# When V is written to DRAM and read back: both transfers moved to later points of the slot, with two staging buffers

**Profiler page.** One profiled execution on the slowest core, in us unless ns is written; L12 is line 12 of the kernel. 1 busy time (PEld: TensorE's weight loads), 2 busy tenths in 40 slices (PEclk: granted clock), 3 DMA queues, 4 the chain that ended last, 5 costly groups with the idle time before them and its releaser, 6 DMA issues.

```text
span 1927.9 us, 74238 instructions
## 1 busy us (share of the span) xinstructions
PE 1682.0 (87%) x33124; PEld 1327.2 (69%) x33124; DVE 1325.8 (69%) x1586; ACT 1137.1 (59%) x2212; POOL 1057.6 (55%) x899
## 2 busy tenths in 40 slices
PE   7668998989888899999998899889999989998976
PEld 5357777767677777677777677767777677776763
DVE  3547877767666777777777677767877767766732
ACT  3236675666565665666664665655765665664632
POOL 2346665665555656566665556555666656555500
PEclk8769999999999999999999999999999999999988
DMA  3004444344343443454343443434453433442330
GB/s 108 28 18 111 111 117 108 91 101 109 81 118 95 109 94 91 110 129 106 87 106 84 106 119 98 104 78 107 111 129 87 106 91 84 107 95 77 101 78 22
DMA packets 95437, 183.65 MB, mean 95 GB/s; under 512 B 10024, under 2 KB 29440, under 8 KB 95104
## 3 DMA queue, kind: packets, MB, share of 16 engines
q1 hardware_dynamic: 95120, 178.91, 36.7%
HBM read 126.45 MB, written 52.56 MB: 93 GB/s over the span
## 4 chain that ended last, share of the span: by engine, by line
PE 55%; issue 16%; DVE 11%; ACT 10%; POOL 8%; DMA 0%; POOLq 0%; DVEq 0%; SPq 0%; ACTq 0%
PE ps L817 42%; PE ps L820 13%; ACT sq L433 4%; DVE rotB L683 4%; DVE ssum L715 2%; POOL rotA L345 2%; POOL rotA L326 2%; DVE nrm L689 2%; ACT prob L460 1%; ACT gl L513 1%; POOL wqk L309 1%; DVE gl L752 1%; ACT L508 1%; ACT L515 1%; POOL ln_r L350 1%
## 5 line engine op out<-in xcount | busy, mean ns | idle before, releaser
L326 POOL TENSOR_TENSOR rotA<-rotA,rotB 128x1024 f32<-128x1024 f32 x192 | 457.0, 2380 | 389.0 <-DVE rotB L683 389.0
L345 POOL TENSOR_TENSOR rotA<-rotA,rinv 128x1024 f32<-128x1024 f32 x192 | 365.5, 1904 | 9.8
L817 PE MATMUL ps<-wqk,x_hl 128*128 128x512 f32 x1152 | 342.0, 432 | 23.4 <-DVE rotB L683 21.5
L433 ACT ACTIVATE sq<-ps 128x1024 f32<-128x1024 f32 x192 | 197.2, 1027 | 218.5 <-PE ps L817 218.2
L679 DVE TENSOR_TENSOR rotA<-ps,rot_tab 128x1024 f32<-128x1024 f32 x192 | 234.7, 1222 | 118.8 <-ACT sq L433 118.5
L689 DVE TENSOR_REDUCE nrm<-sq 128x16 f32<-128x1024 f32 x192 | 233.2, 1215 | 81.6 <-ACT sq L433 81.6
L817 PEld LDWEIGHTS ps<-wqk,x_hl 128*128 128x128 f32 x1152 | 210.4, 191 | 103.0 <-issue 40.8
L449 ACT ACTIVATE qT<-ps 128x512 f32<-128x512 f32 x192 | 114.8, 598 | 209.6 <-PE ps L820 209.6
L820 PE MATMUL ps<-mats,rotA 128*128 128x128 f32 x1552 | 212.0, 280 | 27.2 <-ACT kT L450 16.9
L683 DVE TENSOR_TENSOR rotB<-ps,rot_tab 128x1024 f32<-128x1024 f32 x192 | 233.3, 1215 | 0.0
L820 PE MATMUL ps<-mats,prob 128*128 128x128 f32 x1536 | 215.2, 285 | 15.6 <-issue 12.9
(11 more groups left out here) (124 smaller groups left out, 2434.6 us busy)
## 6 DMA issues: line engine op xcount, KB each, us to landing
Vw<-v_keep SPq DMA_DIRECT2D x192, 512.0 KB, 6.7
v_keep<-Vs SPq DMA_DIRECT2D x96, 512.0 KB, 4.7
rot_tab<-in_c_rot SPq DMA_DIRECT2D x48, 128.0 KB, 6.3
w_raw<-in_c_wqk SPq DMA_DIRECT2D x11, 512.0 KB, 4.6
wo<-in_c_wo SPq DMA_DIRECT2D x6, 512.0 KB, 7.8
w_raw<-in_c_wv SPq DMA_DIRECT2D x5, 512.0 KB, 4.2
w<-in_c_w SPq DMA_DIRECT2D x6, 342.0 KB
kT<-in_L_attn_x SPq DMA_DIRECT2D x4, 256.0 KB, 4.6
```

The costliest lines, as they stand in the source:

```text
L326: gp.tensor_tensor(rotA[:, g % 2, h, :], rotA[:, g % 2, h, :], rotB[:, h, :], ALU.add).then_inc(add_done[h], 1)
L345: gp.tensor_tensor(qk, qk, rinv[:, h, :].unsqueeze(2).broadcast_to([P, HEADS, HD]), ALU.mult).then_inc(scaled[h], 1)
L433: ac.activation(sq[:], ps[:, 0:2, :].rearrange("p a n -> p (a n)"), ACT.Square).then_inc(sq_done[h], 1)
L817: return te.matmul(o, lhsT, rhs, start=start, stop=stop, **kw)
```

**Old kernel.**

| | before |
|---|---|
| median of 3 runs | 1925.47 us (1920.12 to 1925.59) |
| the profiled execution, its span | 1929.67 us, 1927.9 us |
| TensorE busy (matmul) | 1682.0 us, 87% |
| VectorE, ScalarE, GpSimd busy | 69%, 59%, 55% |
| chain that ended last | PE 55%, issue 16%, DVE 11%, ACT 10%, POOL 8%, DMA 0% |
| read `Vw<-v_keep`, 192 issues of 512 KB | 6.7 us from issue to landing |
| write `v_keep<-Vs`, 96 issues of 512 KB | 4.7 us from issue to landing |
| queue of data transfers | 178.91 MB, 36.7% of 16 engines |
| queue q8, kind "instruction" | 262 packets, 4.29 MB, 0.9% of 16 engines |

**Computes.**

```python
DIM, DEPTH, HEADS, DIM_HEAD, WINDOW = 128, 6, 16, 64, 32
INNER = HEADS * DIM_HEAD                      # 1024

def local_attention(q, k, v):
    b, h, n, d = q.shape
    w = WINDOW
    nw = n // w
    bq, bk, bv = (t.reshape(b, h, nw, w, d) for t in (q, k, v))
    def look(t):                              # a window sees itself and the one before it
        p = jnp.pad(t, ((0, 0), (0, 0), (1, 0), (0, 0), (0, 0)))
        return jnp.concatenate([p[:, :, :nw], p[:, :, 1:]], axis=3)
    bk2, bv2 = (look(bk), look(bv))
    ...
    sim = jnp.einsum('bhwie,bhwje->bhwij', bq, bk2) * QK_SCALE
    sim = jnp.where(mask, -jnp.finfo(sim.dtype).max, sim)
    attn = jax.nn.softmax(sim, -1)
    out = jnp.einsum('bhwij,bhwje->bhwie', attn, bv2)
    return out.reshape(b, h, n, d)

for i in range(DEPTH):
    x = attn_layer(shift_tokens(x), Wqkv[i], q_scale[i], k_scale[i], Wo[i]) + x
    x = ffn_layer(shift_tokens(x), ln_g[i], ln_b[i], W1[i], b1[i], W2[i], b2[i]) + x
```

**Change tried.**

`Vs` gets a second buffer, used by turns. In `place(g)` the write of tile g is now issued when `av(g-1)` is done, where it was issued as soon as `Vs` was filled. The two reads are issued when the write has landed and `scores(g+1)` are done; they were issued when the write had landed and `av(g-1)` was done. ScalarE fills a buffer of `Vs` when the write of two tiles before has landed.

```diff
-        Vs = sb("Vs", [P, INNER])
+        Vs = sb("Vs", [P, 2, INNER])
...
                 t = g % TILES
                 sp.wait_ge(v_evac, g + 1)
-                sp.dma_start(v_keep[(t + 1) * P:(t + 2) * P], Vs[:]).then_inc(v_kept, 16)
-                sp.wait_ge(v_kept, 16 * (g + 2))
                 if g:
                     sp.wait_ge(av_done, g)
                 else:
                     sp.wait_ge(l4_out, 3 * CHUNKS)
+                sp.dma_start(v_keep[(t + 1) * P:(t + 2) * P], Vs[:, g % 2]).then_inc(v_kept, 16)
+                sp.wait_ge(v_kept, 16 * (g + 2))
+                sp.wait_ge(s_done, min(g + 2, NT))
                 for r in range(2):
                     rows = bass.AP(v_keep.tensor, ((t + 1) * P - WIN) * INNER + r * HALF,
                                    [[INNER, 2 * WIN], [WIN * INNER, NW], [1, HALF]])
...
             def evac_v(g):
                 act.wait_ge(v_done, g + 1)
-                if g:
-                    act.wait_ge(v_kept, 16 * (g + 1))
-                ac.activation(Vs[:], ps[:, 4:6, :].rearrange("p a n -> p (a n)"), ACT.Copy).then_inc(v_evac, 1)
+                if g >= 2:
+                    act.wait_ge(v_kept, 16 * g)
+                ac.activation(Vs[:, g % 2], ps[:, 4:6, :].rearrange("p a n -> p (a n)"), ACT.Copy).then_inc(v_evac, 1)
```

**Estimate beforehand.** TensorE was taken to bound the kernel, with part of its time idle. 1925 - 56 (gaps removed) + 12 (late reads) = 1881 us, said as 1875 us since other gaps should shrink; range 1840 to 1915 us.

**Outcome.** About level: a run takes 0.49% less time than it did.

| | before | after |
|---|---|---|
| median | 1921.0 us (17 runs) | 1913.25 us (17 runs, 1905.55 to 1922.45) |
| ratio, 95% interval | | 0.9951 (0.9932 to 0.9969) |
| span of the profiled execution | 1927.9 us | 1916.4 us |
| TensorE busy | 1682.0 us | 1674.8 us |
| TensorE waited for "issue" | 102.2 us | 62.0 us |

The change made the kernel 0.5% faster; the forecast, from 1925 to 1875 us, was 2.6%.

The account below looks back on a forecast made before the run.

Parts of the forecast that it names:

- what the gaps are: TensorE's 75 us of issue idle before scores and transposes of the probabilities: instruction fetches queued behind the reads of V.
- the scores would run freely: Ahead of scores and transposes of the probabilities: about three quarters of 75 us of idle time goes away, 56 us.
- all other gaps together: Elsewhere on TensorE: some other gaps of the same kind shrink too, taking the forecast from 1881 to 1875 us.
- The price: At the product with V: late reads make one tile in four wait 0.5 us, 24 x 0.5 = 12 us.
- The slack: From scores' end to product with V: 8.1 us in the short slot; a 6.7 us read fits, 9.0 does not.
- only move to the product with V: Slower case: gaps move to the product with V, late reads then add 0.9 us in most tiles; slower had chance 0.10.

**Why the prediction was off.**

**Main cause of the small gain.** The move took 80.3 us of TensorE's idle time away ahead of the scores, the transposes of the probabilities and the projection, and gave 71.4 us back ahead of the product with V: 47.3 us in which it waited for reads that came late (45 times, at most 3.7 us), and issue gaps that rose from 8.7 to 41.6 us. The kernel gained 0.5% (1921.0 to 1913.25 us, ratio 0.9951, 0.9932 to 0.9969), where 1875 us was forecast. It lies inside the stated range (1840 to 1915 us) only because the range was wide: the forecast gain was 50 us and the measured one 8 us.

**Right: what the gaps are.** The prediction read TensorE's idle time put down to issue as fetches of instructions behind the reads of V, on the critical path. In the traces, each of 198 such gaps of 0.6 us or more ended 1.2 to 1.7 us behind the end of a 16 KB transfer of the instruction queue, and stood where a block of 256 instructions ends. With the reads cut to a quarter the kernel before took 1831.76 us in place of 1924.37, and its issue gaps fell from 102.2 to 24.8 us. With whole reads and three quarters of the scores' matmuls left out, the gaps ahead of the scores went to 0.0 us. Most of the gap time needs both the traffic and the burst, and TensorE's path pays in full.

**Right: that the scores would run freely.** Forecast was a relief of 56 us out of 75 in two groups; 54.0 and 11.3 us of idle time went there, and 15.0 us at the projection, where the forecast had 6 us for all other gaps together. This term was too small rather than too large.

**Wrong: the price, put at 12 us.** This was the step that failed: the idle time added ahead of the product with V was 71.4 us. It failed in two ways.
- *The slack.* A slot in which the product with V began 8.1 us after the scores was taken for a short one, and the landing time of 6.7 us was set against it: one tile in four late, by 0.5 us. But over all tiles of the kernel before, from the end of the scores to the next product with V by the timeline, 8.1 us was the median, and one slot in ten had 7.5 us or less. And the product needs two reads, the second issued 0.6 us behind the first. The 6.7 us are the median over both, which lie apart: 5.1 us for the first and 7.0 us for the second. In the changed kernel the first was issued 0.1 us behind the scores and the second landed 7.75 us after that (median), so that 7.8 us were needed. Nearly every second tile was late (45 of 96), by 1.05 us on average (47.3 / 45). The gaps themselves had been part of the slack: with the reads cut to a quarter the median was 7.6 us.
- *The other burst.* The product with V is 128 small matmuls too, like the scores. The prediction named "only move to the product with V" among the ways to the other side and gave it no share in the likeliest case. 32.9 us of them moved. With the reads cut in the changed kernel they fell from 41.6 to 6.3 us, so it is the reads that hold them up there too, though they had landed when those gaps came (DMA share 0.18 in the window of one). The trace shows how: of the 21 gaps of 0.6 us or more there, 20 had a block of instructions whose transfer began only when the second read had landed, 16 of them 1.0 to 1.3 us behind the landing. In 14 of the 21 the transfer was late as well: it began over 1.5 us behind the place in the stream of instructions behind which it begins after 0.9 us without a read. The late block then met the burst, which itself began when the read had landed.

**The parts of the change by themselves.** With the write alone moved behind the product with V, and the reads issued as soon as it had landed, nothing was gained (ratio 1.0026, 0.9993 to 1.0059), since reads issued 3 us later still run across the scores (83.3 us of issue gaps ahead of scores, transposes and projection). With the reads alone moved behind the scores, and the write issued as early as before, the kernel was slower (1.0087, 1.0055 to 1.0119): the write was issued 1.7 us ahead of the reads and 63 products waited, 63.7 us in all. Neither part is worth anything by itself. That the write was in the reads' way in the last run fits the 8.0 us that the two reads took from first issue to last landing (7.75 us in the full change), and was not tested apart.

**Open.** What the last 8 us are. The two profiled executions differ by 11.5 us, of which 7.2 us are TensorE's busy time and 4.3 us its idle time. With the reads cut to a quarter the change was worth 8.5 us as well (1831.76 to 1823.26 us), without an exchange between scores and product; all issue gaps there differ by 6 us (24.8 and 18.8). It may be the write that no longer runs across the scores, but no run had that with the reads untouched.

**What to carry to other kernels.**

Idle time of TensorE put down to "issue" in a stretch of many tiny matmuls, with the DMA engines full, was worth its whole length and more in this kernel. To tell what it is, see whether the gaps end at a fixed distance behind transfers of the instruction queue, and whether they stand a multiple of 256 instructions apart; then look for which transfer of data is in flight and which bursts of instructions come within a few microseconds of it. Moving such a transfer helps only if there is a place as long as the transfer that touches no burst; here each slot of 16 to 20 us had two bursts, and the 7.8 us that the reads need from the end of one left nothing before the other. To judge the slack, take its distribution over all slots, count a split transfer from its first issue to its last landing, and take off the gaps that the change is meant to remove.

**What the runs showed of the hardware.**

- TensorE's instructions came in blocks of 256 (262 transfers of 16 KB for 67118 instructions), and it stopped in front of a block that was late. In seven traces each of the 198 "issue" gaps of 0.6 us or more ended 1.2 to 1.7 us behind such a transfer, at the same place of the count by 256. A transfer took 1.1 us (median) with or without the reads; what the reads delayed is its start.
- A gap can cost more than its length. After the longest gap of the kernel before, 4.11 us, the granted clock was 0.57 over 4 us, from 1.00 ahead of it. In the changed kernel, around a gap of 1.34 us in the product with V, the windows before, across and after it (length, TensorE busy and instructions, granted clock, DMA share, GB/s) show the same:

```profile
1055.00:1058.60 3.60, 3.15 (x21) 1.00 1.04 239
1058.60:1061.10 2.50, 1.13 (x92) 1.00 0.18 66
1061.10:1065.00 3.90, 3.89 (x48) 0.56 0.35 137
```

  It was not so behind every gap: behind 21 of 53 in the kernel before, and 18 of 33 in the changed one, the mean clock of the next 4 us was below 0.95. What ran there ran slower: the matmuls of the projection took a mean of 294 ns with gaps ahead of them and 277 ns without, and those of queries and keys 432 ns before and 449 ns after, when the gaps had moved ahead of them. So the exchange did not lower TensorE's busy time by much either (1682.0 to 1674.8 us, with 195 us of the span at the lower clock in both), where cutting the reads to a quarter lowered it to 1649.2 us (145 us at the lower clock).
- Instructions are not free traffic: 0.9% of the DMA engines' time (262 blocks of 16 KB) was behind some 5% of this kernel's: with the reads of V cut to a quarter the ratio was 0.9522.
